# The second product of a smoothed softmax, taken over 32 columns in place of 128

## What was changed

The second product of each group writes columns 0 to 31 of its result in place of 0 to 127, the matrices `mg` have 160 columns in place of 256, and VectorE fills only those 160. The number of instructions stays as it was.

```diff
-    mg = [sbt("mg%d" % i, [128, 256], BF16) for i in range(3)]
+    mg = [sbt("mg%d" % i, [128, 160], BF16) for i in range(3)]
...
-                    m = e.matmul(o, exps[(t - 1) % 3][:, gi * 128:(gi + 1) * 128],
-                                 mg[(t - 1) % 3][:, 128:256], start=False, stop=True)
+                    m = e.matmul(o[:, 0:32], exps[(t - 1) % 3][:, gi * 128:(gi + 1) * 128],
+                                 mg[(t - 1) % 3][:, 128:160], start=False, stop=True)
...
-                e.tensor_scalar(mg[0][:, 128:256], mcat[:, 128:256], r, c2, ALU.mult, ALU.mult)
+                e.tensor_scalar(mg[0][:, 128:160], mcat[:, 128:160], r, c2, ALU.mult, ALU.mult)
...
-                e.tensor_scalar(mg[t % 3][:], mcat[:], r, c2, ALU.mult, ALU.mult).then_inc(q["mg_d"], 1)
+                e.tensor_scalar(mg[t % 3][:], mcat[:, 0:160], r, c2, ALU.mult, ALU.mult).then_inc(q["mg_d"], 1)
```

## The program it belongs to

```python
windows = diffs[:, clip(idx, 0, S - 2), :]            # idx = pos - 8 + k, k = 0..7
combined = pos_weights * tanh(2 * mag)
dots = einsum('bswd,gd->bswg', normed, guidance)
g_weights = softmax(2 * dots / norms, axis=-1)
influence = einsum('bswg,gd->bswd', g_weights, guidance)
blended = 0.6 * normed + 0.4 * influence
trajectories = (blended * combined).sum(axis=2) / weight_sum
```

## The kernel as it stood

| What | Value |
|---|---|
| Time, median of 3 | 1815.01 us (1814.96 to 1906.83) |
| Profiled execution | 1814.65 us; span of its slowest core 1812.2 us |
| Spans of the 8 cores | 1806.0 to 1812.2 us, granted clock 0.995 to 0.998 |
| PE busy | 1766.4 us, 97% of the span |
| DVE busy | 725.6 us, 40% |
| Chain that ended last | PE 93%, DMA 4%, DVE 1%, issue 1% |
| Products of the tile's own columns (L580) | 128, busy 18.1 us |
| Products of the tile in front (L583) | 124, busy 17.6 us |

### One profiled run, no edit

The page is one execution under the profiler, slowest core; times in us unless marked ns, Lnnn a source line. Parts: engine busy times, 40 slices in busy tenths (PEclk is TensorE's granted clock), DMA queues, the critical chain, the costliest instruction groups (busy, mean ns, idle before and its releaser), DMA issues.

```text
span 1812.2 us, 25453 instructions; the slowest of 8 cores (1806.0 to 1812.2 us)
## 1 busy us (share of the span) xinstructions
PE 1766.4 (97%) x8898; PEld 825.0 (46%) x8898; DVE 725.6 (40%) x1253; ACT 516.6 (29%) x773; POOL 222.3 (12%) x466
## 2 busy tenths in 40 slices
PE   5998999999999999999999999999999999999996
PEld 2443444444444444444444444444444444544443
DVE  2363635433353433534335334352244423354143
ACT  2332233222423223232233223332233222332222
POOL 1101121121101111101101110101010010101020
PEclk9999999999999999999999999999999999999998
DMA  8999889787787767668565664443443443434401
GB/s 155 208 199 197 157 164 192 167 176 168 157 204 170 177 173 167 164 187 185 164 175 158 191 186 164 140 142 138 163 140 129 150 165 132 168 107 151 163 1 47
DMA packets 48218, 287.14 MB, mean 158 GB/s; under 512 B 5728, under 2 KB 6112, under 8 KB 25056
## 3 DMA queue, kind: packets, MB, share of 16 engines
q1 hardware_dynamic: 33840, 190.08, 31.2%
q0 software_dynamic: 14112, 95.43, 31.1%
q10 hardware_dynamic: 144, 0.03, 0.0%
HBM read 336.90 MB, written 44.04 MB: 210 GB/s over the span
## 4 chain that ended last, share of the span: by engine, by line
PE 93%; DMA 4%; DVE 1%; issue 1%; ACT 0%; POOL 0%; DVEq 0%; SPq 0%; POOLq 0%; ACTq 0%
PE ps L660 35%; PE ps L631 18%; PE ps L722 16%; PE ps L570 6%; PE ps L707 5%; PE ps L613 3%; PE ps L549 3%; PE ps L460 2%; DMA ring<-w_gu 2%; PE ps L758 2%; DMA tg<-wlT 1%; PE ps L608 1%; PE ps L745 1%; PE ps L604 1%; DMA xa<-x 0%
## 5 line engine op out<-in xcount | busy, mean ns | idle before, releaser
L660 PE MATMUL ps<-xn0T,ring 128*128 128x512 bf16 x3072 | 686.1, 380 | 11.1 <-ACT sgt L1283 7.4
L660 PEld LDWEIGHTS ps<-xn0T,ring 128*128 128x128 bf16 x3072 | 299.3, 98 | 368.7 <-issue 16.6
L631 PE MATMUL ps<-xn0T,ring 128*128 128x512 bf16 x1536 | 339.4, 381 | 1.4 <-ACT xn0T L1173 1.4
L1027 DVE TENSOR_TENSOR h<-ps,sgt 128x512 bf16<-128x512 f32 x192 | 132.6, 691 | 484.3 <-PE ps L660 384.3
L722 PE MATMUL ps<-ring,h 128*128 128x512 bf16 x1344 | 294.6, 379 | 0.0
L1283 ACT ACTIVATE sgt<-ps 128x512 bf16<-128x512 f32 x192 | 114.6, 597 | 459.0 <-PE ps L660 458.6
L631 PEld LDWEIGHTS ps<-xn0T,ring 128*128 128x128 bf16 x1536 | 149.5, 98 | 177.6 <-issue 4.4
L722 PEld LDWEIGHTS ps<-ring,h 128*128 128x128 bf16 x1344 | 130.7, 98 | 153.6
L570 PE MATMUL ps<-wl_tern,xn1T 128*128 128x512 bf16 x512 | 115.7, 379 | 1.8 <-ACT trs L1224 1.8
L893 DVE TENSOR_TENSOR kvs<-ps,kc 128x512 bf16<-128x512 f32 x64 | 44.2, 690 | 150.6 <-PE ps L631 150.6
L707 PE MATMUL ps<-ring,trs 128*128 128x512 bf16 x448 | 99.0, 379 | 0.0
(11 more groups left out here) (177 smaller groups left out, 1306.8 us busy)
## 6 DMA issues: line engine op xcount, KB each, us to landing
ring<-b_gu SPq DMA_DIRECT2D x54, 1024.0 KB, 5.7
ring<-w_gu POOLq DMA_DIRECT2D x42, 1024.0 KB, 13.0
ring<-b_kvr SPq DMA_DIRECT2D x36, 768.0 KB, 4.7
ring<-w_d POOLq DMA_DIRECT2D x24, 1024.0 KB, 10.8
ring<-b_d SPq DMA_DIRECT2D x22, 1024.0 KB, 5.4
ring<-w_kvr POOLq DMA_DIRECT2D x28, 768.0 KB, 9.4
out<-tg SPq DMA_DIRECT2D x30, 512.0 KB, 7.0
b_gu<-ring SPq DMA_DIRECT2D x12, 1024.0 KB, 9.9
```

The lines of the kernel that those rows point to most:

```text
L631: m = e.matmul(ps[:, KVR_BANKS[n % 6], :], wv[:, k, i, :], xn0T[:, i, :], start=(i == 0), stop=(i == DB - 1))
L660: m = e.matmul(ps[:, (2 * hb + k) % 4, :], wv[:, hb % 2, k, i, :], xn0T[:, i, :], start=(i == 0), stop=(i == DB - 1))
L1027: e.tensor_tensor(h_sb[:, hb, :], ps[:, (2 * hb + 1) % 4, :], sgt[hb % 2][:], ALU.mult).then_inc(q["h_d"], 1)
```

## A guess before measuring

TensorE was taken to bound the stretch; some 2 us saved at its narrower products, the last chunk's few tenths included and nothing from VectorE, gave 1813.0 us, range 1808 to 1818 us.

## Measured

The kernel needs nearly the same time, 0.21% less.

The changed kernel took 1811.04 us (median of 14 runs) beside 1814.52 us for the kernel before (14 runs). The ratio is 0.9979 with a 95% interval of 0.9971 to 0.9988, that is 2.2 to 5.3 us less and in the middle 3.8 us; the two medians are 3.5 us apart. A few runs of each kernel fell into a slow state, in which cores show a lower granted clock: the medians are over all runs, the ratios and intervals over the fast ones alone. The gain is small, but clear of the noise.

What follows compares the result with a forecast made beforehand.

Steps and rivals of the forecast that it cites:

- the 2 us: Saving forecast for the 124 products of the tile in front, taken between 5.1 us and nothing.
- ceiling of 5.1 us: At 124 products of the tile in front, cost goes by columns: 55 ns falls to about 14, saving 41 ns each.
- floor of nothing: At the same products, loads of 128 weight columns set the 55 ns pace; narrowing only leaves a gap, saving nothing.
- What TensorE no longer does comes off the end almost one for one: Small products between two hidden blocks: TensorE, busy 97% of the span, has no idle time before them.
- the way to the other side: Loads set the pace, nothing saved; shifted buffers or core spread end the slowest core at about 1817 us; no separate chance.
- VectorE's shorter matrix: VectorE's matrix falls from 413 towards 298 ns, 31 times 0.1 us, some 3 us; nothing of it reaches the end.

## Afterwards

### Why the prediction was right, and which term was off

The prediction was 1813.0 us within 1808 to 1818, some 2 us below the 1815.01 us measured first; measured were 1811.04 us beside 1814.52, a gain of 3.8 us by the ratio (0.9979, 0.9971 to 0.9988). It took the 2 us as a middle between a ceiling of 5.1 us and a floor of nothing.

- **The main cause: each of the 124 products of the tile in front holds TensorE for about 25 ns in place of 55.** The block of eight products, four with the tile's own columns and four with those of the tile in front, lasts 0.33 us in place of 0.45, and 0.12 us times 31 tiles is 3.7 us. With the product narrowed alone, VectorE and the buffers as before, the kernel took 1810.36 us beside 1813.78 (ratio 0.9981, 0.9971 to 0.9991).
- **What TensorE no longer does comes off the end almost one for one: right.** It is busy for 97% of the span and takes these products in order between two hidden blocks. 3.7 us less in the blocks are 3.8 us less in the time, within 2.2 to 5.3. With the product left out altogether the block lasts 0.23 us and the kernel took 1807.84 us: about 3 us less again, the size of what left the blocks (0.10 us times 31).
- **The ceiling of 5.1 us, a product that costs by its columns, 14 ns for 32: not reached.** There is a floor. The block of eight lasts 0.33 us with 8 columns as with 32, 0.34 with 64 and 0.45 with 128, so columns count only where they take longer than about 25 ns. The Trainium skill, page "TensorE: Matmul & The Clock Gate", section "Back-to-back issue gap", gives as the isolated gap from one product to the next about 25 ns for 1 to 64 columns, which it calls an issue floor, and 134 cycles for 128, which is 56 ns at 2.4 GHz. The timelines, with a load of weights in front of every product, agree for 8 and 32 columns (26 ns from the block) and for 128 (56 ns), and show a little more for 64 (28 ns). That it is the issue and not the load that sets the lower one, no run here shows.
- **The floor of no gain, loads of 128 columns that set the pace of 55 ns: wrong.** After the change two such loads start 0.02 us apart. Before, the load followed the product's pace; it did not make it.
- **The term that was off is the 2 us taken between the two.** It was a middle between two mechanisms of which at most one could hold, and neither did: what held was the larger of the floor and the columns. The saving measured 30 ns at each product, not the 16 ns of 2 us in 124 products. The range held both mechanisms and the way to the other side (1809.9, 1815.0 and 1817 us), so that the time fell into it says little for the account; the number inside it was a guess.
- **VectorE's shorter matrix is worth nothing at the end: right, but its size was off.** It was to fall from 413 ns towards 298 and fell to 363. The 298 ns were those of an instruction with one factor for each row; this one has two, and no run here tests that this is the reason. With VectorE's part alone the kernel took 1813.19 us beside 1813.78 (ratio 0.9996, 0.9986 to 1.0005).
- **The way to the other side, a slowest core that ends later because buffers moved: did not happen.** The product narrowed with every buffer in its place gave a gain of the same size (1810.36 us beside 1813.78) as the whole change, which moved them.

### What to carry to other kernels

Price a small product by the distance from its start to the next one, not by the length of its record: here the record fell by 40 ns of 219, the distance by 30 of 55. Cutting columns of zeros pays where TensorE sets the end, down to about 64 columns in this stream; from 64 to 8 the block of eight lost only 0.01 us. Do not cut the columns of the weights between wide products for the same reason: going from 128 to 32 columns of weights and back cost some 200 ns a pair.

### What the runs showed of the hardware that was not expected

A load of 32 columns of weights between loads of 128 is dear. Its record is not longer (92 ns, beside 96 for 128 columns), but the products around it are 150 and 130 ns apart where they were 56 and 25 ns with 128 columns throughout, and the kernel took 1833.78 us beside 1813.77. At each change the load starts only together with its own product (317.75 us for both), where with 128 columns throughout it starts with the product in front (316.21 us, its own product at 316.27), and the added 0.1 us is of the size of the load's length. The Trainium skill, page "TensorE: Matmul & The Clock Gate", section "Weight-path perf modes — Fast Weight Load (FWL) and DoubleRow", says that a fast load is on when the number of weights is 128 and the type is not fp32. That two kinds of load in turn cost 100 ns a change would fit, but no run here separates the kind of load from the smaller output.

The kernel before pays this price too, and the changed one still does. The products of the tile in front in `num`, on the matrix `mc`, have 32 columns of weights and stand between products with 128: in the kernel before, two products take 0.52 and 0.54 us up to the next change, where two of 512 columns take 0.43. The 0.2 us at each of 31 tiles are 6 us, an estimate from these rows and more than the change brought. Whether weights of 128 columns, filled up with zeros, would give it back, no run here tested.
